# Down products of the FFN as three products of rounded parts, one place later

### Which function is being tuned?

```python
# layer 0: group norm, attention of 8 heads over 1024 pixels, projection
qkv = einsum('oc,bcl->bol', qkv_w, group_norm(x)) + qkv_b
weight = softmax(einsum('bhct,bhcs->bhts', q * scale, k * scale))
h = einsum('oc,bcl->bol', proj_w, einsum('bhts,bhcs->bhct', weight, v)) + proj_b
x = x + h
# layer 1: a 1x1 convolution and a feed-forward part, both behind an rms norm and a gelu
x = x + conv1x1(gelu(rmsnorm2d(x, norm1_w)), conv_w, conv_b)          # 128 -> 128 channels
h = gelu(conv1x1(rmsnorm2d(x, norm2_w), ffn_w1, ffn_b1))              # 128 -> 512
x = x + conv1x1(h, ffn_w2, ffn_b2)                                    # 512 -> 128, the down products
```

### What was edited?

The weights of the down products are split into a rounded part and a rest, once. Each of the 128 down products becomes three fp32r products. For the first half of an image ScalarE evaluates each gelu twice, once whole and once rounded, and GpSimd subtracts; for the second half VectorE rounds and subtracts, two of the four tiles in the image's own `refine` and two in the next. In TensorE's list the second down half of image c moves behind the hidden products of the first half of image c + 1. The result of each half has a store of its own.

```diff
@@ -194,6 +194,21 @@
         def act2(t, m):
 
             return probs[:, HB * t + m, :]
+
+        second_high = [q_stack[:, 1, i, :, :, :].rearrange("p a b f -> p (a b f)") for i in range(2)]
+        second_low = [k_stack[:, 2, 1, 0:HALF], k_stack[:, 2, 1, HALF:2 * HALF], q_high[:, HALF:2 * HALF],
+                      q_low[:, HALF:2 * HALF]]
+
+        def act2_high(t, m):
+
+            part = slice(HALF * (m % 2), HALF * (m % 2) + HALF)
+            return k_stack[:, 0, m // 2, part] if t == 0 else second_high[m // 2][:, part]
+
+        def act2_low(t, m):
+
+            return k_stack[:, 1, m // 2, HALF * (m % 2):HALF * (m % 2) + HALF] if t == 0 else second_low[m]
+
+        w2_high, w2_low = k_stack[:, 2, 0, 0:HIDDEN], k_stack[:, 2, 0, HIDDEN:2 * HIDDEN]
 
         averager = sb("averager", [128, 32])
         rms_in, rms_out, mean_eps, eps, neg_halves = (sb(name, [128, 16]) for name in (
@@ -261,9 +276,10 @@
         normed1_ready, normed2_ready = sem("normed1_ready"), sem("normed2_ready")
         act1_rounded, act1_split, normed2_rounded, normed2_split = (
             sem("act1_rounded"), sem("act1_split"), sem("normed2_rounded"), sem("normed2_split"))
+        act2_split, act2_rounded = [sem("act2_split0"), sem("act2_split1")], sem("act2_rounded")
         conv_ready, conv_taken, hidden_ready, act2_ready, ffn_ready, result_ready, result_out = (
             sem("conv_ready"), sem("conv_taken"), sem("hidden_ready"), sem("act2_ready"), sem("ffn_ready"),
-            sem("result_ready"), sem("result_out"))
+            sem("result_ready"), [sem("result_out0"), sem("result_out1")])
 
         def run(eng, slot, lead_in, refine, project_last=lambda: None):
             for b in range(-2, IMAGES - 1):
@@ -601,7 +617,14 @@
                 if part == 3:
                     normalise(IMAGES - 1)
 
+            def rests_of_first_gelu(c):
+                for m in range(HB):
+                    pool.wait_ge(act2_ready, c * (NT * HB) + m + 1)
+                    nc.gpsimd.tensor_tensor(out=act2_low(0, m), in0=act2(0, m), in1=act2_high(0, m).bitcast(fp32),
+                                            op=ALU.subtract).then_inc(act2_split[0], 1)
+
             def refine(c):
+                rests_of_first_gelu(c)
                 if norms(c):
                     inverse_rms(CHAINS + c)
 
@@ -857,10 +880,12 @@
             def down(c, t):
                 at_least(pe, result_ready, c * NT + t)
                 for m in range(HB):
-                    pe.wait_ge(act2_ready, c * (NT * HB) + (t * HB + m + 1))
-                    at = 128 * m
-                    mm = nc.tensor.matmul(psum[:, OUT_BANK, :], w2[:, at:at + 128], act2(t, m),
-                                          start=(m == 0), stop=(m == HB - 1))
+                    pe.wait_ge(act2_split[t], c * HB + m + 1)
+                    features = slice(128 * m, 128 * m + 128)
+                    out, first, last = psum[:, OUT_BANK, :], m == 0, m == HB - 1
+                    nc.tensor.matmul(out, w2_high[:, features], act2_high(t, m), start=first, stop=False)
+                    nc.tensor.matmul(out, w2_low[:, features], act2_high(t, m), start=False, stop=False)
+                    mm = nc.tensor.matmul(out, w2_high[:, features], act2_low(t, m), start=False, stop=last)
                 mm.then_inc(ffn_ready, 1)
 
             def sum_squares(first, second, out):
@@ -903,8 +928,8 @@
                     sums_of(0)
                     pe.wait_ge(acc_taken, UNITS * NT)
                     pe.wait_ge(ffn_weights_in, 48)
+                    pe.wait_ge(weights_split, 3)
                     down(0, 0)
-                    down(0, 1)
                     return
                 if c == 1:
                     pe.wait_ge(proj_taken, IMAGES * NT)
@@ -914,9 +939,9 @@
                 hidden(c, 0)
                 if norms(c):
                     sums_of(c)
+                down(c - 1, 1)
+                hidden(c, 1)
                 down(c, 0)
-                hidden(c, 1)
-                down(c, 1)
 
             def project_last():
                 b = IMAGES - 1
@@ -932,6 +957,7 @@
             nc.tensor.matmul(misc[:, 0:1], wp[:, :], params[:, V_B:V_B + 1], start=True, stop=True).then_inc(bias_ready, 1)
             pe.wait_ge(bias_taken, 1)
             run(pe, slot, lead_in, refine, project_last)
+            down(IMAGES - 1, 1)
 
 
         @block.scalar
@@ -1026,13 +1052,18 @@
                     act.wait_ge(hidden_ready, c * (NT * HB) + (t * HB + m + 1))
                     if m == 0:
                         at_least(act, ffn_ready, c * NT + (t - 1))
-                    nc.scalar.activation(act2(t, m), psum[:, HIDDEN_BANKS[m], :], ACT.Gelu,
-                                         bias=params[:, FFN_B1 + m:FFN_B1 + m + 1]).then_inc(act2_ready, 1)
-
-            def store(c):
-                act.wait_ge(result_ready, c * NT + NT)
+                    gelu = nc.scalar.activation(act2(t, m), psum[:, HIDDEN_BANKS[m], :], ACT.Gelu,
+                                                bias=params[:, FFN_B1 + m:FFN_B1 + m + 1])
+                    if t == 0:
+                        gelu = nc.scalar.activation(act2_high(0, m), psum[:, HIDDEN_BANKS[m], :], ACT.Gelu,
+                                                    bias=params[:, FFN_B1 + m:FFN_B1 + m + 1])
+                    gelu.then_inc(act2_ready, 1)
+
+            def store(c, t):
+                act.wait_ge(result_ready, c * NT + t + 1)
                 settled(act, ffn_weights_in, 16)
-                act.dma_start(d["out"][one(c)].squeeze(0), result).then_inc(result_out, 16)
+                act.dma_start(d["out"][one(c)].squeeze(0)[:, HALF * t:HALF * t + HALF],
+                              result[:, HALF * t:HALF * t + HALF]).then_inc(result_out[t], 16)
 
             def activate(n):
 
@@ -1071,12 +1102,14 @@
                     square_behind(0)
                 else:
                     square_in_front(c)
-                    store(c - 1)
+                    store(c - 1, 0)
                     square_behind(c)
                     gelu_hidden(c, 0)
                     if has_image(c + FIRST - 1):
                         activate(c + FIRST - 1)
                 gelu_hidden(c, 1)
+                if c > 0:
+                    store(c - 1, 1)
                 if c == 0:
                     activate(FIRST - 1)
                 if has_image(c + CONV - 1):
@@ -1097,8 +1130,10 @@
                                  bias=params[:, PROJ_B:PROJ_B + 1]).then_inc(bias_taken, 1)
             act.wait_ge(bias_taken, 1)
             run(act, slot, lead_in, refine, project_last)
-            store(IMAGES - 1)
-            act.wait_ge(result_out, 16 * IMAGES)
+            store(IMAGES - 1, 0)
+            store(IMAGES - 1, 1)
+            act.wait_ge(result_out[0], 16 * IMAGES)
+            act.wait_ge(result_out[1], 16 * IMAGES)
 
 
         @block.vector
@@ -1262,6 +1297,7 @@
                     square_of(0, square1)
                     square_of(1, square2)
                 if part == 2:
+                    split_weights(3, w2, w2_high, w2_low)
                     take_sums(2)
                     norm_in_front(2)
                     norm_behind(0)
@@ -1276,6 +1312,8 @@
                 if has_image(c + CONV):
                     convolved(c + CONV, 0)
                     convolved(c + CONV, 1)
+                if c > 0:
+                    split_second_gelu(c - 1, (2, 3))
                 if c > 0 and norms(c):
                     take_sums(CHAINS + c)
                 if has_image(c + FIRST - 1):
@@ -1285,17 +1323,27 @@
                 if c == 0:
                     take_sums(CHAINS)
                     dve.wait_ge(scores_ready, UNITS * TILES)
-                output_half(c, 0)
+                if c > 0:
+                    output_half(c - 1, 1)
                 if has_image(c + FIRST - 1):
                     activate(c + FIRST - 1)
                 if has_image(c + CONV - 1):
                     norm_behind_rest(c + CONV - 1)
-                output_half(c, 1)
+                split_second_gelu(c, (0, 1))
+                output_half(c, 0)
+
+            def split_second_gelu(c, tiles):
+                for m in tiles:
+                    dve.wait_ge(act2_ready, c * (NT * HB) + HB + m + 1)
+                    nc.vector.tensor_copy(act2_high(1, m), act2(1, m)).then_inc(act2_rounded, 1)
+                for m in tiles:
+                    dve.wait_ge(act2_rounded, c * HB + m + 1)
+                    nc.vector.tensor_tensor(out=act2_low(1, m), in0=act2(1, m), in1=act2_high(1, m).bitcast(fp32),
+                                            op=ALU.subtract).then_inc(act2_split[1], 1)
 
             def output_half(c, t):
                 dve.wait_ge(ffn_ready, c * NT + t + 1)
-                if t == 0:
-                    at_least(dve, result_out, c * 16)
+                at_least(dve, result_out[t], c * 16)
```

(2 more changed lines are left out.)

### Where does the old version spend its time?

One profiled execution on the slowest core, in us unless ns is written; L12 is line 12 of the kernel. 1 busy time (PEld: TensorE's weight loads), 2 busy tenths in 40 slices (PEclk: granted clock), 3 DMA queues, 4 the chain that ended last, 5 costly groups with the idle time before them and its releaser, 6 DMA issues.

```text
span 1642.2 us, 29687 instructions
## 1 busy us (share of the span) xinstructions
PE 1597.0 (97%) x10602; PEld 673.1 (41%) x10602; DVE 1437.9 (88%) x2414; ACT 1341.2 (82%) x2479; POOL 333.4 (20%) x411
## 2 busy tenths in 40 slices
PE   4999999999999999999999999999999998899999
PEld 2433333333333333333343434343434333455555
DVE  4999999999999999999999999999999993455552
ACT  1389898989898989888888888888898887576664
POOL 3101121111111111121111111111111131321220
PEclk8799999999999999999999999999999998999999
DMA  6133333333333333333333333333333320233331
GB/s 120 30 48 60 61 60 61 60 61 60 61 60 61 60 61 60 61 60 60 60 61 60 61 60 61 47 60 48 60 48 60 49 63 29 88 112 117 104 99 69
DMA packets 58610, 105.91 MB, mean 64 GB/s; under 512 B 32864, under 2 KB 33632, under 8 KB 58464
## 3 DMA queue, kind: packets, MB, share of 16 engines
q1 hardware_dynamic: 55968, 95.11, 33.6%
q10 hardware_dynamic: 2496, 8.91, 1.5%
HBM read 34.48 MB, written 9.05 MB: 27 GB/s over the span
## 4 chain that ended last, share of the span: by engine, by line
PE 91%; DVE 4%; SPq 2%; DMA 1%; issue 1%; ACT 0%; POOL 0%; ACTq 0%; DVEq 0%; POOLq 0%
PE psum L749 30%; PE psum L733 20%; PE psum L715 17%; PE psum L862 7%; PE psum L639 4%; DVE maxes L1131 3%; PE psum L833 2%; PE psum L834 2%; PE psum L835 2%; PE psum L631 2%; PE psum L676 2%; SPq L371 2%; PE psum L870 1%; DMA q_stack<-rows 1%; DMA k_stack<-k_low 1%
## 5 line engine op out<-in xcount | busy, mean ns | idle before, releaser
L1131 DVE TENSOR_REDUCE maxes<-psum 128x1 f32<-128x512 f32 x2048 | 1257.4, 684 | 44.7 <-PE psum L715 38.9
L1019 ACT ACTIVATE probs<-psum 128x512 f32<-128x512 f32 x2048 | 1076.3, 598 | 156.7 <-PE psum L733 143.3
L715 PE MATMUL psum<-k_stack,q_stack 62*128 62x512 f32 x2048 | 700.1, 441 | 7.4 <-DMA k_stack<-k_low 5.2
L733 PE MATMUL psum<-q_stack,k_stack 64*128 64x512 f32 x2048 | 686.8, 437 | 3.1 <-DMA q_stack<-rows 1.6
L749 PE MATMUL psum<-probs,values 128*32 128x512 f32 (+1 forms) x5120 | 573.2, 520 | 0.0
L733 PEld LDWEIGHTS psum<-q_stack,k_stack 64*128 64x128 f32 x2048 | 330.7, 186 | 312.5 <-ACT probs L1019 270.7
L715 PEld LDWEIGHTS psum<-k_stack,q_stack 62*128 62x128 f32 x2048 | 337.1, 187 | 262.8 <-DVE maxes L1131 231.9
L749 PEld LDWEIGHTS psum<-probs,values 128*32 128x32 f32 x5120 | 100.9, 108 | 194.7 <-issue 190.4
L493 POOL CAST parts<-neg_max 128x16 fp32r<-128x16 f32 x64 | 12.5, 196 | 549.1 <-DVE neg_max L1110 549.1
L862 PE MATMUL psum<-probs,first_weights 128*128 128x512 f32 x256 | 116.6, 598 | 0.9 <-DVE raw L1299 0.9
L1029 ACT ACTIVATE probs<-psum,params_sb 128x512 f32<-128x512 f32 x128 | 82.0, 686 | 20.9 <-PE psum L835 14.8
(11 more groups left out here) (95 smaller groups left out, 926.4 us busy)
## 6 DMA issues: line engine op xcount, KB each, us to landing
q_stack<-q_high SPq DMA_DIRECT2D x128, 128.0 KB, 3.8
k_stack<-k_high SPq DMA_DIRECT2D x128, 128.0 KB, 5.2
values<-inv_rms_rows SPq DMA_DIRECT2D x32, 512.0 KB, 5.0
x_sb<-in_x SPq DMA_DIRECT2D x16, 512.0 KB, 7.4
q_stack<-rows SPq DMA_DIRECT2D x512, 2.0 KB
attn<-raw SPq DMA_DIRECT2D x128, 64.0 KB, 2.3
inv_den<-inv_den_rows SPq DMA_DIRECT2D x128, 64.0 KB, 2.3
out<-raw ACTq DMA_DIRECT2D x16, 512.0 KB, 6.7
```

The source lines that it names most:

```text
L715: nc.tensor.matmul(bank_of(max_place[tile]), q_stack[used, place, p, chunk % 4, chunk // 4, :], k_stack[used, place, p, HALF * key_half:HA ...
L733: nc.tensor.matmul(psum[:, tile % BANKS, :], k_stack[used, place, p, 128 * chunk:128 * chunk + 128], q_stack[used, place, p, :, t, :], sta ...
L1019: nc.scalar.activation(probs[:, tile % PROBS, :], psum[:, tile % BANKS, :], ACT.Exp, scale=SCALE).then_inc(probs_ready, 1)
L1131: nc.vector.tensor_reduce(maxes[:, chunk // 4, j, 4 * p + chunk % 4, key_half:key_half + 1], bank_of(max_place[max_tile(u, s, k)]), axis=A ...
```

### How long did it take before?

| what | value |
|---|---|
| median of three runs | 1645.16 us (1644.55 to 1646.99) |
| the profiled execution's own time | 1644.33 us |
| its span | 1642.2 us |
| TensorE matmul busy | 1597.0 us, 97% |
| VectorE busy | 1437.9 us, 88% |
| ScalarE busy | 1341.2 us, 82% |
| GpSimd busy | 333.4 us, 20% |

### Did it help?

Run time went up by 1.2%.

The changed kernel takes 1664.76 us (median of four runs, 1663.16 to 1666.96) against 1644.86 for the kernel before in the same session: a ratio of 1.0123, 95% interval 1.0111 to 1.0136, so 19.9 us slower. The prediction was 1669 with a range of 1658 to 1679. The profiled execution has a span of 1664.8 us, 22.6 more than before; it is the slowest of the four (1666.96 us), so its parts add up to more than the 19.9 us between the medians.

What follows compares the result with a forecast made beforehand. The prediction took the loop through ScalarE and VectorE, about 16.6 us per image, to bind instead of TensorE. About 20 us for twelve images, 1 for the first and 3 at the end gave 1645 + 24 = 1669 us, range 1658 to 1679.

Steps and rivals of the forecast that it cites:

- TensorE gains: Last stage, down halves: twelve rounded products take about 2.75 us against 3.59 for eight plain records; both halves save about 1.5 us per image.
- The strongest rival: Last stage: queued gelus or splits overlap more, TensorE goes on binding, 15 images save 1.5 us each: 1623 us; chance of faster 0.09.
- the loop that binds instead: Last stage, in-order ScalarE and VectorE work between conv results: grows from 12.4 to about 16.6 us, above TensorE's 14.91.
- Twelve images: Images carrying the whole load in the last stage: +1.7 us each, about +20 us.
- GpSimd fits behind the gelus: Last stage: GpSimd's rests and the inverse rms still fit behind the gelus; no time added for them.
- the first image, +1 us: First image of the last stage: it gains ScalarE work, +1 us.
- the end, +3 us: End of the kernel: split, product and output of the last half stand one behind another, about +3 us.
- The sum 20 + 1 + 3 = 24: Whole kernel: added time of the full images, first image and end, 24 us on top of 1645.

### Why was the prediction right, and where it missed?

**The outcome and its main cause.** The kernel became 19.9 us slower (1664.76 against 1644.86). Making the rounded parts and their rests (what the rounding leaves off) lengthens two loops through the in-order lists of ScalarE, VectorE and GpSimd beyond the 14.91 us that TensorE needed per image before; in the changed kernel a full image takes 16.16 us on average. With GpSimd's rests cut to 8 of 512 columns an image takes 15.97 us in nine of twelve cases, the loop of ScalarE and VectorE alone; with ScalarE's second gelu left out it takes 15.77, the loop over GpSimd, the inverse rms and its DMAs. Those cuts gave 3.9 and 4.7 us; both together gave 19.8, and with them the time of the kernel before (1645.01 us). That neither single cut helps much and the pair gives everything shows that both bind.

**Right: TensorE gains and does not get it.** The prediction held that three rounded products take less than one plain one, 1.5 us per image less. With nearly all of the parts' making left out an image takes 13.66 us against 14.91, 1.25 less, with TensorE busy 19.80 of 20 us, and the kernel 1631.26 us. The gain of 1.5 was thus 0.25 too large. Plain records follow each other every 0.43 us, two to a product, rounded ones every 0.23. The Trainium skill, page FP8 and Floating Point Precision, section TensorE Precision Notes, says that true fp32 takes four passes through the array; the trace comes near that, 2 x 0.43 / 0.23 = 3.7. The strongest rival, 1623 us because TensorE goes on binding, failed on that condition: TensorE is busy for only 17.52 of 20 us in the changed kernel. Where it was busy almost throughout again, the kernel took 1631.26 us.

**Right: the loop that binds instead.** The prediction named conv results, square, eight gelus, two passes, four gelus, rounding, rest, splits, output, and back, at 16.6 us (its own terms, 12.4 + 2.40 + 1.9, add up to 16.7). With GpSimd's rests cut to 8 columns, where this loop stands by itself, it measured 15.97: 1.43 to the square, 0.97 to the first gelu, 4.56 for eight gelus, 2.05 for two passes, 2.32 for four gelus, 0.96 for the rounding, 1.14, 1.88 and 0.66 for rest, splits and output. The mis-sized term is the length of each piece: the records were added whole, while the next record on the same engine starts about 0.1 us before the last one ends. A square was put at 1.06 where 0.97 lie from its start to the next, and eight gelus at 4.80 where 4.56 lie. Twelve images cost 15.0 us, not 20.

**Wrong: GpSimd fits behind the gelus.** The prediction said that GpSimd's rests and the inverse rms still fit. They do not: four rests take 7.0 us, the inverse rms starts behind them, and the norm that waits for it comes 0.26 us too late for ScalarE in the longer half of the images (16.35 instead of 15.97 us). With the second gelu left out, which also takes 0.6 us per two images from this loop itself, it still held every image at 15.77 us. It hardly shows in the sum, 16.16 instead of 15.97 on average, only because the other loop is as long.

**Wrong: the first image, +1 us.** The prediction counted 1 us for the first image, for ScalarE's added work. It cost 5.3 (20.96 us against 15.69). GpSimd's list has the last image's normalisation ahead of the first rests, and the normalisation waits for a DMA until 1412.01 us; the first rest starts at 1414.32 us and TensorE's first down product at 1416.71, where before it started at 1408.78. TensorE stood idle for 5.9 us ahead of it, and its granted clock is 0.50 from 1414.4 to 1424.6 us (1.2 instead of 2.4 GHz), where the kernel before had 1.00. With GpSimd's rests cut to 8 columns the first image takes 17.84 us instead of 20.96, so 3.1 of the 5.3 go with the rests. In that run, too, the clock is 0.50 for 6.8 us, and the twelve products of the first half follow each other every 0.43 us instead of 0.23: they take 5.39 us, and about 2.8 at the higher clock, an estimate from the 0.23. By that estimate the lower clock costs about 2.6 us there, which covers the 2.1 that are left. It is read from the trace; no run tested it.

**Wrong: the end, +3 us.** The prediction had splits, product and output of the last half one behind another for 3 us more. From the last conv results on, the kernel takes 0.6 us more, the last three images included. Rounded products at the end may save TensorE what the serial splits cost, and the last store is 256 KB instead of 512; neither was tested. The sum 20 + 1 + 3 = 24 came near 19.9 in part by luck: a first image too cheap by 4 stood against images too dear by 5 and an end too dear by 2.

**Still hidden behind both: a third loop.** With the second gelu left out and the rests cut most images take 14.70 us, no less. The path, read from the trace, is VectorE's rest of the normed image, its splits (the roundings and subtractions for the second half), output, conv results, square, sums of squares, the down half moved ahead of the second hidden half, last gelu, rounding. Cutting the splits to 8 columns as well brings 13.66, which shows that they lay on it.

### What carries over to other kernels?

Before work is moved from the busiest engine to others, follow each path through their in-order lists from one iteration to the next and add it up, start to start; that VectorE and ScalarE were idle for a third of the steady part before said nothing of it. Count every loop, those that close over two iterations and pass through DMAs too: here cutting one of two nearly equal loops gave 4 to 5 us and cutting both gave 20. Work that is put at the head of a list, ahead of something with a long tail such as a round trip through DRAM, lengthens that tail's loop even where the engine has time to spare.

### What did the runs show of the hardware?

VectorE and GpSimd slow each other. VectorE's norm of 128 x 1024 elements, with two operands in SBUF, takes 1.28 us alone and 2.32 beside GpSimd's rests; a subtraction of 128 x 512 takes 0.69 alone and, with VectorE's splits moved behind the conv results, 1.78 beside the rests; the output of half an image, with one operand in PSUM, stays at 0.74 beside them. A rest on GpSimd takes 1.28 us at best and 2.26 in the median of the steady part. The Trainium skill, page SBUF — State Buffer, section Who interferes with whom, says that a VectorE instruction with two SBUF inputs contends with a GpSimd instruction that reads SBUF, and one with at most one SBUF input, outside the two-port modes, does not; the trace agrees on both, with 1.04 and 1.09 us more for the norm and the subtraction and nothing for the output. One operand in SBUF alone is no guarantee: in the first image two roundings of 128 x 512 on VectorE take 2.91 us together beside the rests, and 0.76 in the steady part.

```profile
1417.57 2.91 DVE L1338 CAST q_stack<-probs 128x512 fp32r<-128x512 f32 x2
```
